# Attention mixing in f16 halves, with copies, weight splits and key sums moved between engines

**Profiler page.** One profiled execution on the slowest core, in us unless ns is written; L12 is line 12 of the kernel. 1 busy time (PEld: TensorE's weight loads), 2 busy tenths in 40 slices (PEclk: granted clock), 3 DMA queues, 4 the chain that ended last, 5 costly groups with the idle time before them and its releaser, 6 DMA issues.

```text
span 192.6 us, 2504 instructions; the slowest of 8 cores (186.7 to 192.6 us)
## 1 busy us (share of the span) xinstructions
PE 152.9 (79%) x769; PEld 98.0 (51%) x769; DVE 132.0 (69%) x402; ACT 93.1 (48%) x190; POOL 87.5 (45%) x105
## 2 busy tenths in 40 slices
PE   0588778997979998988674649599947899589994
PEld 0365455564747775435233427246635667344593
DVE  1876888969990169798888766505999992567340
ACT  2035874774142347648779525327664442142240
POOL 7320003998699930841799910087991920000000
PEclk9999999999999999699788557969999999969999
DMA  5999999999999999910000000000000000000000
GB/s 133 256 398 313 307 306 305 340 343 343 325 264 337 348 354 334 351 75 0 0 3 0 3 0 2 0 0 0 0 2 3 0 0 0 0 3 0 0 0 27
DMA packets 6492, 26.35 MB, mean 137 GB/s; under 512 B 1104, under 2 KB 2256, under 8 KB 5072
## 3 DMA queue, kind: packets, MB, share of 16 engines
q1 hardware_dynamic: 6480, 26.20, 41.8%
HBM read 26.07 MB, written 0.13 MB: 136 GB/s over the span
## 4 chain that ended last, share of the span: by engine, by line
PE 44%; DVE 35%; ACT 9%; issue 6%; DMA 3%; SPq 2%; ACTq 0%; DVEq 0%
PE PS L539 7%; PE PS L778 4%; PE PS L1054 3%; DMA R<-in_l_dca 3%; DVE R L1946 3%; PE PS L749 3%; PE PS L860 3%; PE PS L1112 3%; PE PS L1102 3%; DVE R L1750 2%; DVE mx L1936 2%; PE PS L745 2%; PE PS L746 2%; PE PS L747 2%; SPq L343 2%
## 5 line engine op out<-in xcount | busy, mean ns | idle before, releaser
L539 PE MATMUL PS<-idf,R 128*128 128x128 f32 x120 | 20.8, 293 | 9.8 <-DVE wv L1953 2.9
L539 PEld LDWEIGHTS PS<-idf,R 128*128 128x128 f32 x120 | 14.6, 147 | 20.1 <-DVE R L1946 5.8
L749 PE MATMUL PS<-R,xt 128*128 128x352 f32 (+1 forms) x72 | 23.8, 476 | 0.0
L482 POOL TENSOR_TENSOR R<-R 128x512 f16<-128x512 f32 x18 | 21.2, 1178 | 1.4
L749 PEld LDWEIGHTS PS<-R,xt 128*128 128x128 f32 x72 | 13.3, 190 | 6.9 <-issue 1.4
L490 POOL TENSOR_TENSOR kr<-kr,half 128x4 f32<-128x4 f32 x8 | 9.5, 1190 | 13.8 <-DVE kr L1773 10.3
L778 PE MATMUL PS<-R 128*128 128x256 f32 x52 | 12.5, 384 | 1.9 <-ACT R L1265 1.9
L503 POOL TENSOR_TENSOR R<-R 128x512 f32<-128x512 f32 x6 | 7.5, 1264 | 14.0 <-ACT xt L1242 14.0
L1402 ACT ACTIVATE R<-PS,bi,qr 128x256 f32<-128x256 f32 x16 | 8.9, 564 | 9.6 <-DVE bi L1938 9.6
L1252 ACT ACTIVATE R<-PS,ln 128x352 f32<-128x352 f32 (+1 forms) x12 | 7.1, 596 | 12.8 <-PE PS L749 9.6
L481 POOL CAST R<-R 128x512 f16<-128x512 f32 x18 | 11.5, 639 | 2.3 <-DMA R<-in_w_gu 1.4
(11 more groups left out here) (341 smaller groups left out, 382.6 us busy)
## 6 DMA issues: line engine op xcount, KB each, us to landing
R<-in_w_gu SPq DMA_DIRECT2D x8, 704.0 KB, 16.3
R<-in_w_gu SPq DMA_DIRECT2D x4, 1024.0 KB, 17.9
R<-in_w_dn SPq DMA_DIRECT2D x2, 1408.0 KB, 16.3
wo<-in_l_o SPq DMA_DIRECT2D x2, 1024.0 KB, 16.8
R<-in_w_dn SPq DMA_DIRECT2D x1, 2048.0 KB, 18.1
wq<-in_l_q SPq DMA_DIRECT2D x1, 2048.0 KB, 23.9
wv<-in_l_v SPq DMA_DIRECT2D x2, 512.0 KB, 13.8
wk<-in_l_k SPq DMA_DIRECT2D x1, 1024.0 KB, 21.2
```

Source lines behind the costliest of these rows:

```text
L482: P.do(pool.tensor_tensor(lo, raw3(i), hi, ALU.subtract), s_wl)
L539: return pe.transpose(dst, src, ident)
L749: m = pe.matmul(bank, xt[:, k, :], wgu[:, c, part, k, :], start=(k == 0), stop=(k == KD - 1))
```

**Old kernel.**

| | before |
|---|---|
| median of 3 runs | 195.03 us (194.26 to 215.96) |
| profiled execution | 194.53 us, span 192.6 us on its slowest core |
| busy share of the span | PE 79%, DVE 69%, ACT 48%, POOL 45% |
| 134 to 145 us (start of the l3 pairs) | DVE 10.72 of 11 us, PE 7.64, ACT 7.25, POOL 9.61 |
| 145 to 160 us (rest of the l3 pairs) | DVE 13.48 of 15 us, PE 13.84, ACT 6.01, POOL 6.28 |
| 160 to 170 us (tail, next block's start) | PE 7.14 of 10 us, DVE 3.88, ACT 2.08, POOL 0.00 |
| l3 mixing on PE in 134 to 170 us | 20 records, 7.5 us |
| DVE idle ahead of its last addition of the first feed-forward part (68.16 us) | 5.04 us |

**Task.**

```python
# x: (4, 256, 256); ctx: (4, 256, 128); four blocks, each x = x + f(norm(x)); this is the last one's attention
def _L3_xattn_ref(hidden_states, encoder_hidden_states, Wq, Wk, Wv, Wo, gq, gk):
    def rmsnorm(x, g, eps=1e-5):
        var = jnp.mean(jnp.square(x), axis=-1, keepdims=True)
        return x * jax.lax.rsqrt(var + eps) * g
    q = (hidden_states @ Wq).reshape(B, Sq, H, D)          # H = 16 heads of D = 128
    k = (encoder_hidden_states @ Wk).reshape(B, Skv, H, D)
    v = (encoder_hidden_states @ Wv).reshape(B, Skv, H, D)
    q = rmsnorm(q, gq)
    k = rmsnorm(k, gk)
    scores = jnp.einsum('bqhd,bkhd->bhqk', q, k) * scale
    attn = jax.nn.softmax(scores, axis=-1)
    out = jnp.einsum('bhqk,bkhd->bqhd', attn, v).reshape(B, Sq, H * D)
    return out @ Wo
...
# block 2's attention (16 heads of 16, one softmax over 240 keys and one over the last 16), cut to its end
    ctx = _attn(qT, k, v) ; ctx_dca = _attn(qT, k_dca, v_dca)
    return (ctx + ctx_dca) @ Wo + bo
...
# block 3's experts: weights Wg, Wu, Wd (two experts get low-rank additions), router over 8
```

**Patch.** In l3 the turned attention is no longer copied by VectorE as f32. ScalarE copies it to f16 (`l3_copy_turned`), and VectorE writes what is left, PSUM less that copy, as a second f16 half (`l3_lo`); the next turn and the mixing wait for that second half. POOL splits the context once (`cs3`), and the mixing becomes three f16 products (high x high, low x high, high x low) in place of one f32 product. The third query sum (R3) moves ahead of X3 on VectorE. VectorE splits the second chunk of the last feed-forward weights (4 pieces) at the end of the first feed-forward part; POOL splits fewer pieces and in another order. In the second attention ("l2") VectorE makes all key sums ahead of the splits, ScalarE copies the first joined half after the seventh pair of exponentials in place of the sixth, and TensorE multiplies it one step later. One load is issued earlier, and several semaphores are merged.

```diff
--- before.py
+++ after.py
@@ -127,7 +127,7 @@
         wk3r, wv3r = sb("wk3", [128, H3 * HD3]), sb("wv3", [128, H3 * C])
         wk3, wv3 = wk3r[:, :], wv3r[:, :].rearrange("p (h c) -> p h c", h=H3)
         q3t = wk3r[:, :].rearrange("p (h t) -> p h t", h=H3)
-        p3t = wv3r[:, :].rearrange("p (g k h t) -> p g k h t", g=2, k=NK, h=HG)
+        p3t = wv3r[:, :].bitcast(f16).rearrange("p (s g k h t) -> p s g k h t", s=2, g=2, k=NK, h=HG)
 
 
         R3 = sb("R3", [128, F0 + 4 * 512])
...
@@ -206,7 +208,8 @@
 
         def split3(i):
 
-            v = (raw3(i - 1) if i else first3).bitcast(f16)
+            v = (first3, first3b)[i // (2 * KD)] if i in (0, 2 * KD) else raw3(i - 1)
+            v = v.bitcast(f16)
             return v[:, 0:CW3], v[:, CW3:2 * CW3]
 
         xth = xq1[:, :].bitcast(f16).rearrange("p (k t) -> p k t", k=KD)
...
@@ -380,7 +385,6 @@
                     rest = slice(2 * VO0, H3)
                     sp.dma_start(wv3[:, rest], d["l3_v"][:, rest]).then_inc(s_in["vo1"], 16)
                     sp.dma_start(wo3[:, rest], d["l3_o"][:, rest]).then_inc(s_in["vo1"], 16)
-                if c == 2:
                     load(wk3, "l3_k", s_in["k3"])
                     sp.wait_ge(s_tt, 1)
                     sp.wait_ge(s_kv, 2)
...
@@ -473,6 +477,8 @@
                     if i == 0:
                         pool.wait_ge(s_tt, 1)
                         pool.wait_ge(s_vf, NK)
+                    if i == 4 * KD:
+                        pool.wait_ge(s_w1, 2 * KD)
                     if i < NPC * 2 * KD:
                         pool.wait_ge(s_wgu[i // (2 * KD)], 32)
                     else:
...
@@ -509,7 +515,7 @@
                 P.go(pool.tensor_tensor(r, r, half[:, :].broadcast_to([128, HG]), ALU.pow), s_qr)
 
             down = NPC * 2 * KD
-            split_weights(range(down - 4))
+            split_weights(range(2 * KD))
             for c in range(3):
                 l3_scale_keys(c)
             l2_query_gain()
...
@@ -521,15 +527,18 @@
                 lora_add(i)
             for c in range(4, NK * HG):
                 l3_scale_keys(c)
+            split_weights(range(down - 4, down - 1))
             lora_add(4)
             pool.wait_ge(s_fc, 4)
+            P.do(pool.tensor_copy(cs3[:, 0, :, :], ctx3[:, :, :]))
+            P.go(pool.tensor_tensor(cs3[:, 1, :, :], ctx3[:, :, :], cs3[:, 0, :, :], ALU.subtract), s_la)
             lora_add(5)
-            split_weights(range(down - 4, down - 2))
+            split_weights(range(down - 1, down))
             l3_query_scale(0)
             l3_query_scale(1)
-            split_weights(range(down - 2, down))
+            split_weights(range(down, down + 2))
             l3_query_scale(2)
-            split_weights(range(down, down + 3))
+            split_weights(range(down + 2, down + 3))
             l3_query_scale(3)
             split_weights(range(down + 3, SPLITS))
 
...
@@ -722,7 +731,7 @@
                 def gate_up(c):
                     pe.wait_ge(s_wgu[c], 16 * (layer + 1))
                     if layer and c == n_c - 1:
-                        pe.wait_ge(s_la, len(LORA))
+                        pe.wait_ge(s_la, len(LORA) + 1)
                     if c >= 3:
                         pe.wait_ge(s_hd, base + c - 1 - layer)
                     if layer == 0 and c == 0:
...
@@ -735,7 +744,8 @@
                     if layer == 0 and c == 2:
                         pe.wait_ge(s_vc, VO0)
                     if layer and c == 0:
-                        pe.wait_ge(s_wl, SPLITS)
+                        pe.wait_ge(s_wl, SPLITS - 2 * KD)
+                        pe.wait_ge(s_w1, 2 * KD)
                         pe.wait_ge(s_hl, 1)
                     for k in range(KD):
                         for part in range(2):
...
@@ -984,7 +994,7 @@
                 pe.wait_ge(s_jc, k + 1)
                 m = pe.matmul(PS[1][:, 0:D], cxt2[:, k, :], l2o[:, k, :], start=(k == 0), stop=(k == KD - 1))
                 if k:
-                    m.then_inc(s_wo, 1)
+                    m.then_inc(s_res, 1)
 
             if STOP > 4:
                 front()
...
@@ -1018,9 +1028,9 @@
                     l2_values(2 * f)
                     if f == 2:
                         l2_turn_joined(0)
+                    if f == 3:
+                        l2_out(0)
                     l2_values(2 * f + 1)
-                    if f == 2:
-                        l2_out(0)
                 l2_turn_joined(1)
                 l2_out(1)
 
...
@@ -1039,7 +1049,7 @@
                 for k in range(KD):
                     m = pe.matmul(PS[1][:, 0:D], qt5[:, 128 * k:128 * k + 128], w8[:, D * k:D * k + D],
                                   start=(k == 0), stop=(k == KD - 1))
-                m.then_inc(s_p5, 1)
+                m.then_inc(s_res, 1)
                 lora(5)
 
 
...
@@ -1082,7 +1092,7 @@
 
                 pe.wait_ge(s_n3, 2 * n + 2)
                 if n >= 1:
-                    pe.wait_ge(s_p3c, n)
+                    pe.wait_ge(s_p3l, n)
                 for k in range(NK):
                     for q in range(2):
                         at = (k * 2 + q) * T
...
@@ -1092,16 +1102,19 @@
             def l3_mix(n):
 
                 bank, g, heads = MIX[n]
-                pe.wait_ge(s_p3c, 2 * g + (heads.stop + 1) // 2)
+                pe.wait_ge(s_p3l, 2 * g + (heads.stop + 1) // 2)
                 if n < 2:
                     pe.wait_ge(s_q3s, 3 + n)
                     pe.wait_ge(s_q3c, 3 + n)
                 else:
                     pe.wait_ge(s_o3c, n - 1)
-                for k in range(NK):
-                    m = pe.matmul(PS[bank][:, T * heads.start:T * heads.stop], ctx3[:, k, :],
-                                  p3t[:, g % 2, k, heads, :].rearrange("p h t -> p (h t)"),
-                                  start=(k == 0), stop=(k == NK - 1))
+                if n == 0:
+                    pe.wait_ge(s_la, len(LORA) + 1)
+                for part, s in ((0, 0), (1, 0), (0, 1)):
+                    for k in range(NK):
+                        m = pe.matmul(PS[bank][:, T * heads.start:T * heads.stop], cs3[:, part, k, :],
+                                      p3t[:, s, g % 2, k, heads, :].rearrange("p h t -> p (h t)"),
+                                      start=(part == s and k == 0), stop=(s == 1 and k == NK - 1))
                 m.then_inc(s_o3, 1)
 
             def l3_out(n):
...
@@ -1121,7 +1134,7 @@
 
 
             if STOP > 7:
-                pe.wait_ge(s_p3c, H3 // 2)
+                pe.wait_ge(s_p3l, H3 // 2)
                 front()
                 pe.wait_ge(s_fc, 6)
                 router(1, w_r3, E3)
...
@@ -1364,7 +1377,7 @@
                         act.wait_ge(s_el, u - 1)
                     A.go(act.activation(eh2[:, u % 3, :], PS[2 + u % 4][:, :], ACT.Exp, scale=HD2 ** -0.5))
                     A.go(act.activation(ex2[:, u % 2, :], PS[2 + u % 4][:, :], ACT.Exp, scale=HD2 ** -0.5), s_e2)
-                    if u in (5, 7):
+                    if u in (6, 7):
                         k = u // 7
                         act.wait_ge(s_jT, k + 1)
                         A.go(act.activation(cxt2[:, k, :], PS[2 * k][:, 0:128], ACT.Copy), s_jc)
...
@@ -1401,6 +1414,14 @@
                     h = 2 * n + q
                     A.go(act.activation(p3[:, h % 8, :], PS[SCORE_BANKS[n % 3]][:, q * S:q * S + S], ACT.Exp,
                                         bias=bi3[:, h:h + 1], scale=qr3[:, h:h + 1], accum_out=sm3[:, h:h + 1]), s_e3)
+
+            def l3_copy_turned(n):
+                g, q = n // 2, 2 * (n % 2)
+                act.wait_ge(s_p3, n + 1)
+                if g >= 2:
+                    act.wait_ge(s_o3, g - 1)
+                A.go(act.activation(p3t[:, 0, g % 2, :, q:q + 2, :],
+                                    PS[7][:, :].rearrange("p (k h t) -> p k h t", k=NK, h=2), ACT.Copy), s_p3c)
 
             def l3_copy_mixed(n):
                 bank, g, heads = MIX[n]
...
@@ -1414,9 +1435,9 @@
 
             if STOP > 6:
                 front_copy()
-                act.wait_ge(s_la, len(LORA))
-                step3 = {"Q": l3_take_query, "T": l3_copy_query, "E": l3_exp, "M": l3_copy_mixed}
-                for step in "Q0 Q1 T0 Q2 T1 E0 E1 Q3 T2 E2 E3 T3 E4 M0 E5 E6 M1 E7 M2 M3 M4".split():
+                act.wait_ge(s_la, len(LORA) + 1)
+                step3 = {"Q": l3_take_query, "T": l3_copy_query, "E": l3_exp, "P": l3_copy_turned, "M": l3_copy_mixed}
+                for step in "Q0 Q1 T0 Q2 T1 E0 E1 Q3 T2 E2 P0 T3 E3 P1 E4 P2 E5 P3 M0 E6 P4 E7 P5 M1 P6 M2 P7 M3 M4".split():
                     step3[step[0]](int(step[1]))
 
 
...
@@ -1714,6 +1735,17 @@
                                               op0=ALU.mult, op1=ALU.max))
                 V.go(dve.scalar_tensor_tensor(out=w8[:, :], in0=w8b, scalar=1.0, in1=w8a, op0=ALU.add, op1=ALU.mult),
                      s_w8)
+
+            def split_second_chunk(pieces):
+
+                for i in pieces:
```

(66 more changed lines are left out.)

**Outcome.** The kernel now needs 7.1% more time.

The changed kernel takes 209.13 us (median of 10 runs, 206.95 to 211.55) beside 195.13 us for the kernel before (median of 10). The ratio is 1.071, with a 95% interval of 1.065 to 1.077: clearly slower, and outside the range that was given. The profiled execution of the changed kernel took 209.44 us, with a span of 207.7 us on its slowest core.

The account below looks back on a forecast made before the run. The prediction saw the change act most where ScalarE and VectorE hand work over in the last attention. Undisturbed runs of 194.6 us, plus 4.5 there, less 1.3 in l2, were given as 197.6 us, range 193.8 to 200.8.

Parts of the forecast that it names:

- the l3 term: Last attention: closed waits between ScalarE and VectorE, late copies and the tail, less the f16 saving, cost about 4.5 us.
- first f16 copy, query sum: Last attention, third to fourth maxima: first copy stands behind the third pair's exponentials, query sum precedes fourth maxima; plus about 1.5 us.
- ring: Last attention, from fifth pair: VectorE and ScalarE wait in turn, 4.0 us a pair for 3.4; plus 1.5 to 2.5.
- tail, O1: End of last attention: second mix copied late, so its `wo3` product is late; pairs 7, 8 need two hops; plus 1.5 to 2.
- The step that failed: Last attention: ScalarE's late copy delays the output product, claimed for the second mix in the tail; nothing summed for the first.
- The saving of the f16 products: Mixing in last attention: gives back at most 0.4 us for each of three full mixes and two half ones.
- The l2 term: Second attention: seventh pair's exponentials no longer wait for the joined half; last split about 1.3 us earlier.
- VectorE's extra weight pieces: Four added pieces on VectorE, about 1.1 to 1.3 us each, fill 5 us of idling; cost 0 to 0.5 us.

**Why the prediction was wrong.**

**Main cause.** The kernel became 14 us slower because of the order of steps in the last attention, and of the lower TensorE clock that came with the waits it made. The stretch of that attention went from 32.2 to 45.0 us (medians over the cores). Moving steps in TensorE's list alone gave 5.0 us back, moving the f16 copies ahead of the exponentials in ScalarE's list another 4.2, with no instruction added or changed. Making both halves on VectorE, without any hand-over to ScalarE, gave 11.5 back.

**The direction was right, the size of the l3 term was not.** The forecast was 197.6 us; its own terms (194.6, plus 4.5, less 1.3) make 197.8. Measured were 209.13, 14 us more than before. The forecast added 4.5 us for the last attention, and 12.2 came on the slowest core. That attention cut at its maxima, with what was forecast for each stretch:

| stretch, core 0 | before | after | change | forecast |
|---|---|---|---|---|
| first to third maxima | 4.44 | 4.43 | 0.0 | none |
| third to fourth (first f16 copy, query sum) | 3.57 | 5.13 | +1.6 | about +1.5 |
| fourth to sixth (ring) | 6.88 | 8.07 | +1.2 | part of +1.5 to +2.5 |
| sixth to seventh (ring and O0) | 3.40 | 8.71 | +5.3 | part of the same |
| seventh to eighth (ring) | 3.42 | 3.97 | +0.5 | part of the same |
| eighth maxima to the addition (tail, O1) | 10.33 | 13.92 | +3.6 | +1.5 to +2 |

- *The ring of VectorE and ScalarE, 4.0 us a pair in place of 3.4.* Right where nothing else stood in the way: the seventh and eighth maxima lie 3.97 us apart (161.81 and 165.78). It was shown as order and not as a cost of the hand-over: with the copy ahead of the exponentials a pair takes 2.79 us.
- *The step that failed.* The forecast saw that ScalarE's copy of the second mix comes late and holds up the product O1, but it did not carry the same reading to the first mix in the middle of the stage. The sum put nothing for it; it cost 4.7 us (8.71 in place of the ring's 3.97). There the product O0 waits 2.35 us for ScalarE's copy of mix 0. The change moved that copy from ahead of exponentials 5 to behind them and behind f16 copy 3, and these wait for VectorE's maxima. The scores of the seventh pair stood behind O0 in TensorE's list and need none of this. VectorE waited 4.66 us for them. With the scores moved ahead of O0 the seventh maxima came 3.97 us after the sixth. The Trainium skill, "PSUM — Partial Sum Buffer", section "Engine vs sequencer instructions", says that the queues of ScalarE, VectorE and GpSimd are strictly first in, first out and that matmuls run in program order; the traces agree: in the chain that ended last S6 follows O0, at 160.0 us.
- *The clock was left out.* While TensorE waited from 153.9 to 156.25 us its granted clock fell from 1.00 to 0.50 (2.4 to 1.2 GHz), so that O0 took 3.78 us in place of 1.89, and O1 3.38. In the changed kernel the stretch has a mean clock of 0.85, before it had 1.00 (core 0). The windows of the changed kernel before the wait, with it, and in O0:

```profile
150.27:153.24 2.97, 1.03 (x5) 0.57 (x4) 1.43 (x5) 1.47 (x5) 1.55 (x2) 1.00 0.00 0
153.24:156.25 3.01, 0.66 (x5) 0.42 (x5) 1.22 (x3) 2.18 (x6) 0.00 (x0) 0.74 0.02 5
156.25:159.80 3.55, 3.55 (x8) 2.85 (x9) 0.87 (x4) 0.00 (x0) 0.00 (x0) 0.50 0.00 0
```

  Each of the two waits of 2.35 us so cost about 4 us: 2.35 and 1.9 more for O0, 2.35 and 1.5 more for O1. One core of the same execution shows the wait without the clock. On core 7 O0 waited as long, but the clock stood at 1.00:

```profile
153.52 1.99 PE L1125 MATMUL PS<-wo,R 128*128 128x256 f32 x8 [2.34 <-ACT R L1434]
...
156.49 0.69 DVE L1966 TENSOR_REDUCE mx<-PS 128x2 f32<-128x512 f32 x1 [2.06 <-PE PS L1087]
```

  There the seventh maxima came 6.11 us after the sixth, and on the other seven cores 8.3 to 8.7. So of the 5.3 us lost between them on core 0, about 2.7 are the order and 2.6 the clock.

**The saving of the f16 products was right.** Forecast at most 0.4 us a full mix: six f16 products take 1.46 us where the f32 ones took 1.88. It is real, but small beside the waits.

**The l2 term had the wrong sign.** The forecast took 1.3 us off; 2.2 were added. It looked at the exponentials freed from waiting for the joined half, and not at the three key sums that now stand ahead of the first split, for which TensorE's value products wait. With two of the sums put back between the splits l2 took 33.3 to 33.5 us, against 34.6 to 35.3 in the changed kernel and 32.7 to 33.1 in the kernel before: the sums cost 1.3 to 1.9, and what was left of the move saved nothing. Three splits of weights that GpSimd now makes at 108 to 115 us run beside VectorE's join and splits there, and a 128x128 addition of the join took 1.12 us where it had taken 0.29; whether that took away the saving was not tried.

**VectorE's extra weight pieces.** Forecast to cost 0 to 0.5 us, as VectorE idled 5.04 us there. The idle time was all used, and a bit more: TensorE's last product ended at 65.9 us and the addition came at 67.38. Two of VectorE's copies took 1.13 and 1.26 us, while GpSimd made its last two pieces, and the other two 0.43. The Trainium skill, "SBUF — State Buffer", section "Who interferes with whom", says that copies and casts of VectorE in a two-port mode and GpSimd's instructions exclude each other; these durations agree. This is about 1.5 us against 0.5, but with the last attention put back to its old copy, product and lists, and the pieces and the rest of the change left as they are, that stretch took 30.3 us where it had taken 32.2: GpSimd's fewer pieces there gave 1.8 us back.

**What stays open.** With both lists in order, and the halves shared by ScalarE and VectorE, the stretch is 35.7 us (median); with both halves on VectorE it is 33.4, and with the old f32 copy and product 30.3. Part of the first figure is the clock again: two cores whose clock stood at 1.00 took 34.2 us, and four on which O1 ran at about half clock 35.9. That the rest, 0.8 and 3.9 us, comes from the second half's 0.69 us on VectorE between two turns through the one PSUM bank is argued, not shown. Moving only the copy of mix 0 back ahead of exponentials 5 was not tried.

**What to carry to other kernels.**

When work moves to another engine, write down for each engine what stands directly behind the moved step in its list, and follow that to the next engine, at every place where the step occurs and not only at the end; one product that waits must not stand ahead of a ready one that others need. A short copy that another engine waits for belongs ahead of a long step that is not ready any earlier. If a change makes TensorE wait for a few microseconds in the middle of its work, price the work behind the wait at half clock too, as the upper end of the range.

**What the runs showed of the hardware.**

That TensorE's clock falls in so short a gap had not been counted on: after a turn of 0.66 us and a wait of 2.35, the product O0 ran at 0.50 and took 3.78 us in place of 1.89. The length of the wait does not decide it alone. On core 7 the same product took 1.99 us after a wait of 2.34. With both lists in order O1 took 3.45 us on core 0 and 1.89 on core 5, each behind a turn that had waited 2.1 us; on core 0 that turn itself still ran at 1.00, so the clock fell only when TensorE was at work again.
